# Key scaling shared between GpSimd and VectorE, and a new order of spreading and of first loads

## The diff under test

VectorE scales the second and third chunk of the keys right behind the reciprocal, and GpSimd only the first; the transposes wait for both. In the first batch of each group the last spreading (`bc`, 3) stands ahead of two transposes of probabilities instead of behind them. At the start only the rows of the context buffer that are never loaded are cleared, and the loads wait for that alone; the context, the key weights and the key bias are loaded first, and then the rows of x, which were first. A semaphore that only counted passed waits is merged with another one.

```diff
@@ order_a
-            todo += only(ahead, ("cT", n, 2), ("cT", n, 3)) + [("V", j, 2)] + T_(0, 0, 1) + [("bc", 3)]
+            todo += only(ahead, ("cT", n, 2), ("cT", n, 3)) + [("V", j, 2), ("bc", 3)] + T_(0, 0, 1)
@@ phase_a, sync
-            sp.dma_start(x_in[:], x[0:GB].rearrange("b s d -> s b d")).then_inc(x_ld, 16)
...
-            sp.wait_ge(pad_set, 2)
+            sp.wait_ge(pad_set, 1)
             load_context(0, 0)
...
+            for dst, src in kv_loads[:2]:
+                sp.dma_start(dst, src).then_inc(kv_in, 16)
+            sp.dma_start(x_in[:], x[0:GB].rearrange("b s d -> s b d")).then_inc(x_ld, 16)
             q_loads = ((bq_c[:], column(bq, P)), (qw[:], column(qn_w, P)))
-            for loads, loaded in ((kv_loads, kv_in), (q_loads, q_in)):
+            for loads, loaded in ((kv_loads[2:], kv_in), (q_loads, q_in)):
@@ phase_a, gpsimd: scale_keys
-                for e in range(EN):
-                    last = nc.gpsimd.tensor_tensor(kb[:, e, :].rearrange("p (h d) -> p h d", h=KV), kb[:, e, :].rearrange("p (h d) -> p h d", h=KV),
-                                                   k_ss[:, e, :].unsqueeze(2).to_broadcast([EW, KV, HD]), ALU.mult)
-                last.then_inc(kn_set, 1)
+                nc.gpsimd.tensor_tensor(kb[:, 0, :].rearrange("p (h d) -> p h d", h=KV), kb[:, 0, :].rearrange("p (h d) -> p h d", h=KV),
+                                        k_ss[:, 0, :].unsqueeze(2).to_broadcast([EW, KV, HD]), ALU.mult).then_inc(kn_set, 1)
@@ phase_a, vector
-            nc.vector.memset(c_in[:], 0.0).then_inc(pad_set, 1)
+            nc.vector.memset(c_in[96:EW, :, EN - 1, :], 0.0).then_inc(pad_set, 1)
@@ phase_a, vector: key_inverse
                 nc.vector.reciprocal(k_ss[:], k_ss[:]).then_inc(kss_set, 1)
+                dve.wait_ge(kss_set, n * (EN + 1) + (EN + 1))
+                for e in range(1, EN):
+                    last = nc.vector.tensor_tensor(kb[:, e, :].rearrange("p (h d) -> p h d", h=KV), kb[:, e, :].rearrange("p (h d) -> p h d", h=KV),
+                                                   k_ss[:, e, :].unsqueeze(2).to_broadcast([EW, KV, HD]), ALU.mult)
+                last.then_inc(kn_set, 1)
@@ phase_a, tensor: kT
-                        pe.wait_ge(kn_set, g * GB + (jn + 1) if part else 1)
+                        pe.wait_ge(kn_set, g * (2 * GB) + 2 * (jn + 1) if part else 2)
```

More of the change, by code:

```diff
@@ L160, in phase_a @@
         c_ld = [sem(f"c_ld{k}") for k in range(2)]
-        c_st, passed_sp = sem("c_st"), sem("passed_sp")
+        c_st = sem("c_st")
         r_ld, r_st, res_set = sem("r_ld"), sem("r_st"), sem("res_set")
@@ L216, in store_context @@
                 for b in range(2):
-                    hold(sp, t_free[b], tn[b].at(part, g, ("cT", jn, 2 + b)) + 1, passed_sp)
-                hold(sp, c_st, 16 * n + 16, passed_sp)
+                    hold(sp, t_free[b], tn[b].at(part, g, ("cT", jn, 2 + b)) + 1, passed)
+                hold(sp, c_st, 16 * n + 16, passed)
                 sp.dma_start(ctxT[bass.ds(n, 1)].rearrange("o p c -> (o p) c"), cT[:, jn % 2].rearrange("p c e -> p (c e)")).then_inc(c_st, 16)
@@ L1572, in phase_c @@
         half = lambda b: tb[b][:].bitcast(BF16)
-        made, const, pad_set, passed, passed_sp = sem("made"), sem("const"), sem("pad_set"), sem("passed"), sem("passed_sp")
+        made, const, pad_set, passed = sem("made"), sem("const"), sem("pad_set"), sem("passed")
         w_ld, v_ld = sem("w_ld"), sem("v_ld")
@@ L1660, in store @@
             def store(b, k):
-                hold(sp, out_set, b + 1, passed_sp)
+                hold(sp, out_set, b + 1, passed)
                 sp.dma_start(one(out, b), x3[:, k, :]).then_inc(o_st[k], 16)
@@ L1668, in body @@
                     if more:
-                        hold(sp, xint_set, b + 1, passed_sp)
-                        hold(sp, xb_set, b + 1, passed_sp)
+                        hold(sp, xint_set, b + 1, passed)
+                        hold(sp, xb_set, b + 1, passed)
                         sp.dma_start(x_in[:, k, :], one(x2, b + 2)).then_inc(x_ld[k], 16)
-                        hold(sp, pj_full, pjn.at(part, g, ("V", j, 2)) + 1, passed_sp)
+                        hold(sp, pj_full, pjn.at(part, g, ("V", j, 2)) + 1, passed)
                         load_context(b + 2, k)
@@ L1677, in body @@
                     if more:
-                        hold(sp, s_free, 16 * b + 20, passed_sp)
+                        hold(sp, s_free, 16 * b + 20, passed)
                         sp.dma_start(msk[:, k, :], one(mask, b + 2)).then_inc(m_ld[k], 16)
```

## What the kernel has to compute

```
x = x + _L0_xattn_ref(_layernorm(x), ctx, mask, Wq, bq, Wk, bk, Wv, bv, Wo, qn_w, kn_w)
...
q = (hidden_states @ Wq + bq).reshape(b, s, NH, HD).transpose(0, 2, 1, 3)
k = (encoder_hidden_states @ Wk + bk).reshape(b, se, NKV, HD).transpose(0, 2, 1, 3)
v = (encoder_hidden_states @ Wv + bv).reshape(b, se, NKV, HD).transpose(0, 2, 1, 3)
...
q = _rmsnorm(q, qn_w)
k = _rmsnorm(k, kn_w)
scores = jnp.einsum('bhsd,bhed->bhse', q, k) * scale + attention_mask[:, None, :, :]
probs = jax.nn.softmax(scores, axis=-1)
out = jnp.einsum('bhse,bhed->bhsd', probs, v)
return out.transpose(0, 2, 1, 3).reshape(b, s, NH * HD) @ Wo
```

## Where the time went without the edit

| | before |
|---|---|
| median of 3 runs (us) | 4366.9 (4362.24 to 4370.11) |
| the profiled execution's own time / its span (us) | 4365.66 / 4363.9 |
| busy PE / DVE / ACT / POOL (share of the span) | 93% / 56% / 43% / 8% |
| PE busy from 380 to 1900 us, in the first stage (us) | 1465.35 of 1520.00 |
| granted TensorE clock in that stretch | 1.00 |
| the first key projection begins at (us) | 21.84 |

### Profiler output for the unedited kernel

One profiled execution on the slowest core, in us unless ns is written; L12 is line 12 of the kernel. 1 busy time (PEld: TensorE's weight loads), 2 busy tenths in 40 slices (PEclk: granted clock), 3 DMA queues, 4 the chain that ended last, 5 costly groups with the idle time before them and its releaser, 6 DMA issues. The chain is left out here.

```text
span 4363.9 us, 62604 instructions
## 1 busy us (share of the span) xinstructions
PE 4080.0 (93%) x19148; PEld 2238.9 (51%) x19148; DVE 2450.1 (56%) x6098; ACT 1878.1 (43%) x4055; POOL 360.4 (8%) x289
## 2 busy tenths in 40 slices
PE   7999999999999999999994999997699999999998
PEld 3554555555555555555552444443355555555554
DVE  3534525435355254452545888885566666666665
ACT  2323424324244232332424766674245555545554
POOL 0000000000000000000001111212300000000000
PEclk9999999999999999999996999998799999999999
DMA  5113121031120311312103000001411111111110
GB/s 157 42 37 85 42 81 55 31 104 36 62 80 21 100 49 37 85 42 80 40 7 114 25 29 29 34 31 39 138 33 36 34 36 36 29 31 36 34 36 10
DMA packets 150608, 224.98 MB, mean 52 GB/s; under 512 B 8522, under 2 KB 77770, under 8 KB 149761
## 3 DMA queue, kind: packets, MB, share of 16 engines
q1 hardware_dynamic: 150401, 222.43, 16.8%
HBM read 178.96 MB, written 43.45 MB: 51 GB/s over the span
## 5 line engine op out<-in xcount | busy, mean ns | idle before, releaser
L1455 PE MATMUL b_o<-b_w_out,b_hT 128*128 128x512 f32 x800 | 353.8, 601 | 20.4 <-DVE b_y L1327 20.4
L792 PE MATMUL a_pj<-a_xT,a_wqo 128*128 128x400 f32 x1024 | 362.6, 506 | 6.8 <-issue 6.1
L828 PE MATMUL a_pj<-a_wv,a_cT 128*121 128x512 f32 x768 | 360.8, 592 | 0.0
L828 PE MATMUL a_pj<-a_wk,a_cT 128*121 128x512 f32 x768 | 354.6, 596 | 5.5 <-DMA a_kw<-in_L_xattn_kn_w_dram 5.5
L2141 PE MATMUL c_pj<-c_wvT,c_cT 128*121 128x512 f32 x768 | 352.2, 595 | 0.0
L896 PE MATMUL a_pj<-a_qo,a_wqo 128*128 128x400 f32 x1024 | 350.0, 500 | 0.7 <-DVE a_qo L597 0.7
L2138 PE MATMUL c_pj<-c_cT,c_wkT 128*128 128x361 f32 x1024 | 344.0, 474 | 0.0
L1133 ACT ACTIVATE b_sgn<-b_w_raw,b_nt 128x2048 bf16<-128x2048 f32 x150 | 299.9, 1999 | 51.7 <-DVE b_nt L1260 34.4
L357 ACT ACTIVATE a_qo<-a_pj,a_bqw,a_qw 128x400 f32<-128x400 f32 x128 | 87.5, 683 | 503.6 <-PE a_pj L792 503.6
L1779 ACT ACTIVATE c_p<-c_p,c_low 100x361 f32<-100x361 f32 x512 | 301.5, 592 | 5.7 <-DVE c_low L2019 5.3
L343 ACT COPY a_pT<-a_tb 121x384 f32<-121x384 f32 x256 | 122.3, 478 | 421.2 <-PE a_tb L872 419.7
(11 more groups left out here) (259 smaller groups left out, 6364.5 us busy)
## 6 DMA issues: line engine op xcount, KB each, us to landing
a_wqo<-in_L_xattn_Wq_dram SPq DMA_DIRECT2D x32, 1024.0 KB, 5.2
a_wqo<-in_L_xattn_Wo_dram SPq DMA_DIRECT2D x32, 1024.0 KB, 5.6
ctxT<-a_cT SPq DMA_DIRECT2D x32, 726.0 KB, 4.1
c_cT<-ctxT SPq DMA_DIRECT2D x32, 726.0 KB, 5.2
a_c_in<-in_ctx_dram SPq DMA_DIRECT2D x32, 484.0 KB
c_f_in<-in_L_ffn_factors_dram SPq DMA_DIRECT2D x8, 1024.0 KB, 5.6
a_c_in<-in_ctx_dram SPq DMA_DIRECT2D x32, 238.0 KB
a_x_in<-in_x_dram SPq DMA_DIRECT2D x8, 800.0 KB
```

The lines of the kernel that those rows point to most:

```text
L792: last = nc.tensor.matmul(pj_bank(part, u)[:, 0:GT], wq_set(h // 4)[:, c, h % 4 * HD:(h % 4 + 1) * HD], xT[:, c, :], start=c == 0, stop=c ...
L828: last = nc.tensor.matmul(out, cT[:, jn % 2, c, e * EW:(e + 1) * EW], w[:, c, :], start=c == 0, stop=c == DC - 1)
L1455: mm = nc.tensor.matmul(ob[:], hT[:, m, :], w_out[:, m, :], start=m == 0, stop=m == NC_ - 1)
```

## On the chip

The kernel needs nearly the same time, 0.29% less.

The changed kernel takes 4352.58 us (median of 9 runs, 4351.0 to 4355.85) against 4365.01 us before (9 runs, 4362.24 to 4370.11): 12.4 us less. The ratio is 0.9971 with a 95% interval from 0.9961 to 0.9982, so it is faster, by little more than a third of what was forecast. The profiled execution has a span of 4351.8 us (4353.57 us as timed).

The account below looks back on a forecast made before the run. The prediction took TensorE to bound the first stage. Its terms, 28 us (scaling) + 6 us (spreading) - 1 us (start), made 33 us less: 4334 us predicted, range 4322 to 4348.

Parts of the forecast that it names:

- the scaling: Key scaling shared by VectorE and GpSimd ends before TensorE is free: 1.0 of 1.44 us idle saved per batch, 28 us.
- the start: Loads begin about 3 us earlier, but x lands later and layer norm precedes the context's evictions: about 1 us lost, once.
- the spreading: Spreading matmuls placed ahead of the probabilities' transposes fill most of a 1.39 us wait: about 0.8 us seven times, 6 us.
- What bounds the stage: First stage: TensorE bounds it; key transposes wait 42.2 us for GpSimd, probability transposes 9.7 us for VectorE.
- The second wait: VectorE's eviction of probabilities slides about 1.35 us behind its products; the second transpose waits for that bank, some 0.4 us.
- The number of times: Gains in the first stage were counted for 28 waits of key transposes and 7 of probability transposes.
- The way to a slower kernel: VectorE and GpSimd slow each other while scaling: products 1.7 us each, 28 times 0.7 us, 4380 us; chance of slower 0.02.

## Afterwards

### Why the prediction was off

The direction was right, the size was not: 33 us less were forecast and 12.4 measured. Of the 20.6 us that are missing, the scaling lacks 15.8 and the start 7.9, and the spreading brought 1.8 more than forecast (the three measured terms add up to 1.3 us less than the whole). The main cause is that VectorE and GpSimd did not scale keys in SBUF side by side, as was forecast, but in turns. The prediction took VectorE's product for 0.65 us, from an add that reads PSUM, and GpSimd's for 1.0 us, and let them overlap. In fact VectorE's first product took 0.69 us, GpSimd's, started with it, was done 0.90 us later, and VectorE's second another 0.55 us later: 2.14 us in all, in which GpSimd's product lasted 1.54 us and VectorE's second 1.53. With GpSimd left out each VectorE product took 0.69 us, and three on VectorE alone ended after 1.90 us against 2.14 us for two with GpSimd's help. That kernel was 7.7 us faster than the changed one. With the two products moved behind two of VectorE's copies out of PSUM, GpSimd's product took 1.04 us again, and the kernel was 17.0 us faster than the changed one.

Point by point:

- **What bounds the stage.** It was said that TensorE bounds the first stage and that the key transposes wait 42.2 us for GpSimd. That held: with the scaling put back on GpSimd alone, and the rest of the change kept, that wait was 42.3 us again and the kernel took 4364.76 us.
- **The scaling, forecast 28 us, measured 12.2 us.** This step failed. Both engines were to end before TensorE was free, so that the transposes' wait for the scaling vanished. In fact it kept 15.9 us in 28 batches, 0.57 us each, because VectorE's second product had to let GpSimd's go first. In the batch looked at, VectorE began its two at 470.96 us and TensorE was free at 472.71; at 0.69 us each they would have ended by 472.34, an estimate, and in fact they ended at 473.10.
- **The second wait.** That VectorE's eviction of the probabilities would slide behind the products and hold the second three of the six transposes, which need its PSUM bank, by some 0.4 us was right: 9.7 us in 28 batches, 0.35 us each. What was not counted is that the six transposes then run as two blocks of 0.53 us in place of one of 0.83: 0.2 us more per batch. Idle fell from 1.51 to 0.91 us per batch, by 0.6, and the batch became 0.37 us shorter. The 31 batches together became 11.3 us shorter. With VectorE's evictions put ahead of its products, the second wait and the split of the block went, but the wait for the scaling stayed, 18.6 us in 28 batches. That this kernel's 4335.57 us lie near the forecast is chance: it still pays the late start, which the forecast had at 1 us.
- **The number of times.** 28 batches and 7 spreadings were counted, from waits read between 60 and 2000 us. The whole stage has 31 and 8, so both terms were taken a little too few times.
- **The spreading, forecast 6 us, measured 7.8 us.** The mechanism held. In the group looked at idle fell from 1.39 to 0.50 us, and the stretch from 5.00 to 4.02 us; the eight groups together became 7.8 us shorter.
- **The start, forecast 1 us lost, measured 8.9 us.** This step failed too. The order (layer norm ahead of the context's evictions) was seen, but not how late x would land: at 20.50 us, where it landed at 7.86 before. The layer norm and the evictions behind it took another 9.1 us. The first key projection began at 29.61 us in place of 21.84. With x loaded first again, and nothing else, it began at 21.38 us and the kernel took 4343.65 us.
- **The way to a slower kernel.** It was named as the two engines slowing each other, with products of 1.7 us each. That came half true: VectorE's second product came near to it at 1.53 us and its first kept 0.69, so the scaling kept part of its gain. Its sum is short of a term: 28 times 0.7 us on top of 4366.9 make 4386 us, and 4380 only with the 6 us of the spreading taken off.

The sum of what was measured is 12.2 + 7.8 - 8.9 = 11.1 us, against the 12.4 us of the whole. What is left is of the size of the runs' scatter: the nine runs of the changed kernel lie between 4351.0 and 4355.85 us.

### What to carry to other kernels

Before work is split between VectorE and GpSimd, look at where the operands lie. A VectorE duration taken from an instruction that reads PSUM need not hold for one that reads SBUF twice while GpSimd works from SBUF too (0.69 us became 1.53 here). If the two engines take turns, a share given to the slower one lengthens the whole: here three products on VectorE alone ended sooner (1.90 us) than two with GpSimd's one among them (2.14 us). Try GpSimd's work beside VectorE's evictions from PSUM, where neither was stretched here. When loads are put in a new order, follow each load to the first instruction that waits for it, and ask what stands behind that instruction on the same engine: here a layer norm that nothing needed yet held the context's evictions.

### What the runs showed of the hardware

- Two engines that worked from SBUF to SBUF as good as took turns: the one that started first kept its time and the other was lengthened. Where VectorE started 0.05 us ahead, its first product took 0.69 us, GpSimd's 1.54 in place of 1.04, and VectorE's second, started while GpSimd's ran, 1.53. Where GpSimd had started first, it kept 1.04 us, and VectorE's product, started 0.30 us before GpSimd ended, took 0.84. Beside VectorE's copies out of PSUM (0.53 and 0.55 us) GpSimd's product kept its 1.04 us, and so did they. All these products worked on one buffer; whether two in different buffers would take turns was not tried. The Trainium skill, page "SBUF — State Buffer", section "Who interferes with whom", states that a VectorE instruction with two SBUF inputs contends with a GpSimd instruction that reads SBUF, and that one with at most one SBUF input, outside VectorE's two-port modes, does not. The traces agree with both. The same page of the Trainium skill, section "Summary: rules for kernel authors", says of such a pair that the second one to issue fully blocks until the first finishes. The traces agree nearly: GpSimd's product ended 0.90 us after the one ahead of it, a little less than its own 1.04, and the 0.30 us in which VectorE's product lay beside GpSimd's end lengthened it by 0.15 us and not by all 0.30.
- The load of x was issued at 4.50 us and its first reader started at 20.50 us. In the changed kernel 204 GB/s moved from 2 to 10 us and 191 GB/s from 10 to 20 us, together 3.5 MB. The context, the key weights, the key bias and x are 2788 KB, about 2.9 MB. So loads issued behind x had moved at least 0.7 MB before x was whole: being issued ahead did not keep them from taking a share of the bandwidth.
